# Causal attention in a fused layer: fp32r masks, and pv and sums of two neighbouring quads done together behind the scores of both

### Which function is being tuned?

```python
xn = _layernorm(x)
# attention
qkv = einsum('bsd,ed->bse', xn, w_qkv) + b_qkv           # 16 heads, head size 32
q, k = rope(q), rope(k)
scores = einsum('bhqd,bhkd->bhqk', q, k) / sqrt(32)
scores = where(tril(ones((S, S))), scores, finfo.min)
out = einsum('bhqk,bhkd->bhqd', softmax(scores), v)
# feed-forward
gate, up = split(einsum('bsd,hd->bsh', xn, ternary(w_gate_up)), 2)
return x + attn + einsum('bsh,dh->bsd', rms_norm(silu(gate) * up), ternary(w_proj))
```

### What does the change do?

The masks, the identity beside them and the zeros become fp32r (made in fp32 and copied), where they were bf16. The negated maximum is split in two fp32r parts instead of three bf16 ones and turned by fp32 transposes. pv and TensorE's sums no longer stand in each slot: those of quads q-1 and q (q odd) are issued together at the end of slot q, and an even last quad of a group stands alone. The fold moves from the slot after next, behind its first score, to the end of the slot before. BY_PE now holds the diagonal quad of every group and one more of each of groups 4 to 7; GpSimd adds no diagonal quads, and closes a group's sum behind its last full quad. The banks of pv and sums are cleared by an fp32r matmul with zeros in the groups whose first quad there is diagonal.

```diff
-    K["identb"] = sb("identb", [P, P], BF16)
-    K["mask_q"] = sb("mask_q", [P, P], BF16)
-    K["mask_k"] = sb("mask_k", [P, P], BF16)
+    K["identr"] = sb("identr", [P, P], F32R)
+    K["mask_q"] = sb("mask_q", [P, P], F32R)
+    K["mask_k"] = sb("mask_k", [P, P], F32R)
-    K["zeros"] = sb("zeros", [P, G], BF16)
+    K["zeros"] = sb("zeros", [P, P], F32R)
     K["const_step"] = ctx.enter_context(nc.semaphore("const_step"))
     K["const_ready"] = ctx.enter_context(nc.semaphore("const_ready"))
...
+            for to, frm in ((K["identr"], K["ident"]), (K["mask_q"], upper), (K["mask_k"], lower),
+                            (K["zeros"], blank)):
+                own.step(pool.tensor_copy(to[:, :], frm[:, :]))
...
     RING = 6
     BANKS = 2
     MX_BANKS = 3
-    BY_PE = {0: (0,), 3: (2,), 4: (2,), 5: (2, 4), 6: (2, 4), 7: (2, 4, 6)}
+    BY_PE = {0: (0,), 1: (1,), 2: (2,), 3: (3,), 4: (2, 4), 5: (2, 5), 6: (3, 6), 7: (3, 7)}
     COPY_AT = 2
-    NEGATE_STEPS = 3
+    NEGATE_STEPS = 1
     FOLD_LAG = 2
     ROWS = 3 * HD
-    MROWS = 3
+    MROWS = 2
     LOADS = 7 * DMA
     LAST_HEAD_GROUPS = 4
...
     by_pool = [q not in BY_PE.get(g, ()) for g, q in quads]
     pooled_groups = [g for g in range(NG) if any(p for p, quad in zip(by_pool, quads) if quad[0] == g)]
     summed_groups = sorted(BY_PE)
+    last_pooled = {g: max(q for q in range(g) if q not in BY_PE[g]) for g in pooled_groups}
     def pool_quads(n):
...
         return closing(n - FOLD_LAG)
+    def paired(n):
+
+        g, q = quads[n % QUADS]
+        if q % 2 == 0:
+            return [n] if q == g else []
+        return [n - 1, n]
+
     rows_at = {}
     for n in range(2 * QUADS):
         if ended(n):
             at = n + 2
-            while folded(at) or at in rows_at:
+            while folded(at) or folded(at + 1) or at in rows_at:
                 at += 1
             rows_at[at] = ended(n)
     assert max(rows_at) < 2 * QUADS
...
         pt = [sb(f"p{b}", [P, TPG, G], F32) for b in range(RING)]
         pmax = [sb(f"pmax{b}", [P, TPG, NG], F32) for b in range(2)]
         gmax = [sb(f"gmax{b}", [P, TPG], F32) for b in range(2)]
-        rest = sb("rest", [P, TPG], F32)
-        nm = [sb(f"nm{b}", [P, TPG, MROWS], BF16) for b in range(2)]
+        nm = [sb(f"nm{b}", [P, TPG, MROWS], F32R) for b in range(2)]
         acc = [sb(f"acc{b}", [P, 2, G], F32) for b in range(2)]
         accs = [sb(f"accs{b}", [P, G], F32) for b in range(2)]
         ot = [sb(f"ot{b}", [P, G], F32) for b in range(2)]
...
                 last = pe.matmul(mx[c % MX_BANKS][:, 0:w], qst[b][0:ROWS, q], kst[b][0:ROWS, kc * G:kc * G + w],
                                  start=True, stop=not diag)
                 if diag:
-                    last = pe.matmul(mx[c % MX_BANKS][:, w - P:w], K["identb"][:, :], K["mask_q"][:, :],
+                    last = pe.matmul(mx[c % MX_BANKS][:, w - P:w], K["identr"][:, :], K["mask_q"][:, :],
                                      start=False, stop=True)
                 last.then_inc(mx_ready, 1)
...
                 pe.wait_ge(nm_ready, gg + 1)
                 for t in range(TPG):
-                    last = pe.matmul(misc[0:MROWS, t * P:(t + 1) * P], nm[g % 2][:, t, :], K["identb"][:, :],
-                                     start=True, stop=True)
+                    last = pe.transpose(misc[0:MROWS, t * P:(t + 1) * P], nm[g % 2][:, t, :].bitcast(F32),
+                                        K["ident"][:, :])
                 last.then_inc(nmt_ready, 1)
             def scores(m, r, b, quad, j, gg):
...
                 last = pe.matmul(bank[:, w], kst[b][0:ROWS + MROWS, kb * P:(kb + 1) * P],
                                  qst[b][0:ROWS + MROWS, g * G + w.start:(g + 1) * G], start=True, stop=not diag)
                 if diag:
-                    last = pe.matmul(bank[:, w.start:w.start + P], K["identb"][:, :], K["mask_k"][:, :],
+                    last = pe.matmul(bank[:, w.start:w.start + P], K["identr"][:, :], K["mask_k"][:, :],
                                      start=False, stop=True)
                 last.then_inc(st_ready, 1)
+            def clear(bank):
+
+                pe.matmul(bank[:, :], K["zeros"][:, :], K["zeros"][:, :].unsqueeze(1).to_broadcast([P, TPG, P]),
+                          start=True, stop=False, skip_group_check=True)
+
+            def clear_banks(i, n, b, quad, gg):
+
+                g, q = quad
+                if q == g and q == BY_PE[g][0]:
+                    pe.wait_ge(sums_copied, nth(summed_groups, i, b, g) + 1)
+                    clear(sums)
+                if q == g and q == 0:
+                    pe.wait_ge(o_copied, gg + 1)
+                    clear(pv)
+
             def per_quadrant(bank, r, quad, weights, first):
                 g, q = quad
-                if first and g == 0:
-
-                    pe.matmul(bank[:, :], K["zeros"][:, 0:P], K["zeros"][:, :], start=True, stop=False,
-                              skip_group_check=True)
                 for j in range(TPG):
                     w = width(quad, j)
                     last = pe.matmul(bank[j * HD:(j + 1) * HD, w], weights(j), pt[r % RING][:, j, w],
-                                     start=(first and g > 0), stop=(q == g), skip_group_check=True)
+                                     start=(first and q < g), stop=(q == g), skip_group_check=True)
                 return last
             def add_exps(i, n, r, b, quad):
                 g, q = quad
                 pe.wait_ge(p_ready, TPG * (n + 1))
-                if q == BY_PE[g][0]:
-
+                if q == BY_PE[g][0] and q < g:
                     pe.wait_ge(sums_copied, nth(summed_groups, i, b, g) + 1)
                 last = per_quadrant(sums, r, quad, lambda j: K["ones_hd"][:, :], q == BY_PE[g][0])
                 if q == BY_PE[g][-1]:
...
                 g, q = quad
                 pe.wait_ge(p_ready, TPG * (n + 1))
-                if q == 0:
+                if q == 0 and g > 0:
                     pe.wait_ge(o_copied, gg + 1)
                 last = per_quadrant(pv, r, quad, lambda j: vh[b][:, TPG * q + j, :], q == 0)
                 last.then_inc(pv_done, 1)
...
                         if c == 0:
                             pe.wait_ge(qkv_loaded[h % 2], LOADS * (i + 1 + h // 2))
                         max_chunk(2 * MAXES * i + p, h % 2, c)
+                        if j == TPG - 1:
+                            clear_banks(i, n, b, quad, gg)
                         if j == TPG - 1 and n in rows_at:
                             h, g = rows_at[n]
                             misc_free()
                             last_misc = ("rows", group0 + h * NG + g)
                             turn_maxima(last_misc[1], g)
-                        if j == 1 and not by_pool[n % QUADS]:
-                            add_exps(i, quad0 + n, n, b, quad)
-                        if j == 0 and folded(n):
-                            h, g = folded(n)
-                            misc_free()
-                            last_misc = ("fold", group0 + h * NG + g)
-                            fold_group(i, h, last_misc[1], g)
                         if j == TPG - 1 and folded(n):
                             turn_group(last_misc[1])
-                    values(quad0 + n, n, b, quad, gg)
+                    for m in paired(n):
+                        mb, mquad = m // QUADS, quads[m % QUADS]
+                        if not by_pool[m % QUADS]:
+                            add_exps(i, quad0 + m, m, mb, mquad)
+                        values(quad0 + m, m, mb, mquad, group0 + mb * NG + mquad[0])
+                    if folded(n + 1):
+                        h, g = folded(n + 1)
+                        misc_free()
+                        last_misc = ("fold", group0 + h * NG + g)
+                        fold_group(i, h, last_misc[1], g)
                 misc_free()
                 last_misc = ("fold", group0 + 2 * NG - 1)
                 fold_group(i, 1, last_misc[1], NG - 1)
...
             def adds(quad):
                 g, q = quad
-                return 4 if q == g else 1 if q == 0 else 2
+                return 1 if q == 0 else 2
             def negate(own, gg, g):
...
                     pool.wait_ge(nmt_ready, gg - 1)
                 pool.sem_inc(pool_gate, 1)
                 own.step(pool.tensor_copy(parts[:, :, 0], m[:, :]))
-                own.step(pool.tensor_tensor(rest[:, :], m[:, :], parts[:, :, 0], ALU.subtract))
-                pool.sem_inc(pool_gate, 1)
-                own.step(pool.tensor_copy(parts[:, :, 1], rest[:, :]))
-                pool.tensor_tensor(parts[:, :, 2], rest[:, :], parts[:, :, 1], ALU.subtract).then_inc(nm_ready, 1)
+                pool.tensor_tensor(parts[:, :, 1], m[:, :], parts[:, :, 0].bitcast(F32),
+                                   ALU.subtract).then_inc(nm_ready, 1)
             own = Own(pool, pool_step)
             for g in range(LAST_HEAD_GROUPS):
...
```

(32 more changed lines are left out.)

### What did one profiled run look like?

One profiled execution on the slowest core, in us unless ns is written; L12 is line 12 of the kernel. 1 busy time (PEld: TensorE's weight loads), 2 busy tenths in 40 slices (PEclk: granted clock), 3 DMA queues, 4 the chain that ended last, 5 costly groups with the idle time before them and its releaser, 6 DMA issues.

```text
span 3710.3 us, 68032 instructions
## 1 busy us (share of the span) xinstructions
PE 3369.2 (91%) x19569; PEld 1918.1 (52%) x19569; DVE 2339.2 (63%) x4058; ACT 1794.7 (48%) x3487; POOL 2220.2 (60%) x1917
## 2 busy tenths in 40 slices
PE   4767669999999799999999999999999999999998
PEld 3555548888888544444444444444444444444444
DVE  6888853333333376766766767767666676676776
ACT  3444433333333155555555555555555555555555
POOL 3454532222222177867768768777786776876877
PEclk9888879999999799999999999999999999999999
DMA  4747473111111502020120220202202112022020
GB/s 173 231 161 231 164 258 110 46 45 45 45 45 45 125 1 52 1 53 22 32 53 1 52 53 1 52 2 53 52 1 53 32 22 53 1 52 53 1 52 7
DMA packets 245959, 235.19 MB, mean 63 GB/s; under 512 B 203680, under 2 KB 203680, under 8 KB 234528
## 3 DMA queue, kind: packets, MB, share of 16 engines
q1 hardware_dynamic: 245600, 230.98, 22.5%
HBM read 142.87 MB, written 88.08 MB: 62 GB/s over the span
## 4 chain that ended last, share of the span: by engine, by line
PE 45%; POOL 12%; issue 4%; ACT 3%; DVE 1%; POOLq 1%; DMA 0%; ACTq 0%; DVEq 0%; SPq 0%
PE st L977 15%; PE pv L993 12%; POOL acc L1237 9%; PE mx L954 9%; PE sums L993 4%; ACT p L1120 2%; PE misc L1030 2%; POOL accs L1290 2%; PE misc L1038 1%; PE st L980 1%; PE mx L957 1%; DVE pmax L1166 1%; PE misc L965 0%; DMA vh<-v_heads 0%; POOL rest L1251 0%
## 5 line engine op out<-in xcount | busy, mean ns | idle before, releaser
L1166 DVE TENSOR_REDUCE pmax<-mx 128x1 f32<-128x512 f32 (+3 forms) x2352 | 1424.1, 641 | 714.4 <-PE mx L954 572.1
L1120 ACT ACTIVATE p<-st 128x512 f32<-128x512 f32 (+3 forms) x2308 | 1195.1, 563 | 1044.0 <-PE st L977 777.1
L1237 POOL TENSOR_TENSOR acc<-acc,p 128x1024 f32<-128x1024 f32 (+2 forms) x832 | 1301.2, 1564 | 132.8 <-POOL acc L1237 102.3
L977 PE MATMUL st<-qst,kst 99*128 99x512 f32 (+3 forms) x2308 | 1022.4, 444 | 58.9 <-issue 26.1
L954 PE MATMUL mx<-kst,qst 96*128 96x512 f32 (+3 forms) x2352 | 938.5, 404 | 26.7 <-DMA vh<-v_heads 23.6
L977 PEld LDWEIGHTS st<-qst,kst 99*128 99x128 f32 x2308 | 437.6, 190 | 910.5 <-ACT p L1120 769.7
L993 PE MATMUL pv<-p,vh 128*32 128x512 f32 (+3 forms) x4608 | 619.7, 568 | 0.0
L954 PEld LDWEIGHTS mx<-kst,qst 96*128 96x128 f32 x2352 | 460.8, 196 | 63.2 <-issue 24.6
L669 PE MATMUL gu<-m_x_hi,wt 128*128 128x512 f32 x1024 | 399.8, 390 | 24.5 <-DMA wt<-w_ternary 24.5
L670 PE MATMUL gu<-m_x_lo,wt 128*128 128x512 f32 x1024 | 399.5, 390 | 0.0
L1237 POOL TENSOR_TENSOR acc<-p 128x1024 f32<-128x1024 f32 x112 | 265.9, 2375 | 147.4 <-ACT p L1120 142.4
(11 more groups left out here) (123 smaller groups left out, 3762.4 us busy)
## 6 DMA issues: line engine op xcount, KB each, us to landing
qst<-qk_split SPq DMA_DIRECT2D x51, 512.0 KB, 7.9
kst<-qk_split SPq DMA_DIRECT2D x51, 512.0 KB, 13.2
qk_split<-e_hi SPq DMA_DIRECT2D x64, 256.0 KB, 2.0
qk_split<-e_lo SPq DMA_DIRECT2D x64, 256.0 KB, 2.2
wq<-w_mlp SPq DMA_DIRECT2D x9, 1536.0 KB, 9.5
w_ternary<-wqo SPq DMA_DIRECT2D x8, 1536.0 KB, 6.5
wt<-w_ternary SPq DMA_DIRECT2D x7, 1536.0 KB, 22.1
xg<-x SPq DMA_DIRECT2D x9, 1024.0 KB, 12.2
```

What stands on the lines that cost most here:

```text
L977: last = pe.matmul(bank[:, w], kst[b][0:ROWS + MROWS, kb * P:(kb + 1) * P], qst[b][0:ROWS + MROWS, g * G + w.start:(g + 1) * G], start=Tru ...
L1120: act.activation(pt[r % RING][:, j, w], st[(TPG * r + j) % BANKS][:, w], ACT.Exp, scale=SCALE).then_inc(p_ready, 1)
L1166: dve.reduce_max(pmax[g % 2][:, t, kc:kc + 1], mx[c % MX_BANKS][:, 0:w], axis=AX.X).then_inc(mx_read, 1)
L1237: own.step(pool.tensor_tensor(out, a, b, ALU.add))
```

### How fast was the old version?

| what | value |
|---|---|
| time, median of 3 runs (lowest, highest) | 3709.22 us (3709.18, 3710.91) |
| the profiled execution's own time, its span | 3712.33 us, 3710.3 us |
| attention, stretch 1065 to 3700 us: PE, ACT, DVE, POOL busy | 2497.47, 1388.70, 1727.23, 1854.08 of 2635.00 us |
| granted TensorE clock in that stretch | 0.98 |

### What was predicted before the run?

It took TensorE, ScalarE and GpSimd to end the attention loop's waits in turn; 8 us a head from GpSimd and 2 from pairs and masks made 160 over 16 heads, 3709 - 160 = 3550 us, 8 in 10 between 3455 and 3650.

### Did it help?

The kernel now needs 0.86% more time.

| | us |
|---|---|
| before, median of 4 runs | 3710.06 |
| after, median of 4 runs (lowest, highest) | 3742.4 (3741.06, 3745.35) |
| ratio, 95% interval | 1.0086 (1.0073 to 1.0099) |

The change makes the kernel slower by 32 us. Up to 1120 us of the span the two traces agree; the difference lies in the attention loop.

The account below looks back on a forecast made before the run.

Parts of the forecast that it names:

- GpSimd's relief: Attention loop: taking all diagonal quads from GpSimd was to keep 8 of 22 us a head.
- pairs and masks: Attention loop: pairs and mode changes beside masks were to gain 2 us a head.
- the sums on TensorE: Attention loop: TensorE was to pay about the same number of sums matmuls, behind pv, with no cost booked.
- Of the 22 us I expect 8 to be kept: GpSimd's adds and closing sums, 11.7% and 2.4% of the chain, about 22 us a head; 8 expected as gain.
- TensorE pays about the same number of sums matmuls, behind pv: TensorE's sums after the diagonal quads leave GpSimd: about as many matmuls, placed behind pv, no price given.
- The prediction's rival: Attention loop: long blocks, longer pairs with sums and GpSimd's adds make it end at 3740 us; slower given 0.07.
- each pair with sums is 1 us longer: Rival's reason, pairs of quads on TensorE: each pair that holds sums takes 1 us more.
- the long blocks starve ScalarE: Rival's reason: blocks of 3 to 4 us, pv and sums of two quads, leave ScalarE and VectorE dry.
- GpSimd's full adds pace the late groups: Rival's reason: in the late groups GpSimd's adds of full quads still set the pace; no separate size given.

### Why was the prediction wrong?

It said 3550 us, between 3455 and 3650, with 0.89 on faster; the kernel takes 3742.4 us, 0.86% more than before. The main cause, as measured in TensorE's order of before: the change moves the sums of the diagonal quads from GpSimd, which made them beside TensorE almost for nothing (with them left out the time falls by 2.8 us), to TensorE, where each of 112 costs 1.00 us. Of these 112.2 us the full quads given back to GpSimd return 50.2 and the pairs 30.4. Steps that were measured one by one, each against the step before (the median of before was 3710.1 to 3711.3 in the runs that were taken beside them):

| step | us |
|---|---|
| masks in fp32r, maxima in two parts (within the interval) | -3.6 |
| GpSimd's diagonal adds taken away, nothing in their place (not clear of noise) | -2.8 |
| the diagonal quads of groups 1 to 7 summed by TensorE | +112.2 |
| five of TensorE's nine full quads a head given back to GpSimd | -50.2 |
| sums moved to the end of the slot, fold one score and one maximum forward (intervals overlap) | +5.8 |
| pairs | -30.4 |
| sum, 3711.3 to 3742.4 | +31.0 |

Of the forecast gain of 160 us, 128 stood on GpSimd's relief, which gave 2.8; 32 stood on pairs and masks, which gave 30.4 and 3.6; the sums on TensorE, put at nothing, cost 62.

The table is one way from before to after, and the steps do not add up in the same way in another order. With the masks alone the kernel takes 3707.7 us; the new share of quads between TensorE and GpSimd alone adds 59.2 us, the new order of TensorE's work alone (pairs, sums at the end, earlier fold) adds 99.3, and both together add 34.7. So the price of the sums is shown in the order of before; within the pairs it was not measured.

- **The step that failed: "Of the 22 us I expect 8 to be kept".** GpSimd's adds and closing sums held 14% of the chain of waits, 22 us a head, and the prediction booked a good third of it, 128 us in all, as time that ends with the adds. With the diagonal adds taken away and put nowhere, the kernel took 3704.9 us against 3707.7: 2.8 us. The chain follows one path; the time shows that another, on which TensorE's matmuls hold most of the chain once the adds are gone, was just as long. The sign came with a small edit: with the masks alone the adds' share fell from 13.7 to 7.2% and the time by 3.6 us.
- **"TensorE pays about the same number of sums matmuls, behind pv" put no price in the sum at all.** They are 1536 instead of 1280 (12 quads a head for 10), and a diagonal quad costs TensorE as much as a full one, as the times of its four quadrant blocks of 512, 384, 256 and 128 columns show: 0.97 us together, against 0.99 to 1.00 for four of 512. They run side by side, and the widest sets the time. The Trainium skill, TensorEngine Tiling (Array Packing), Key Properties, says that tiles work independently and in parallel; these durations agree. On GpSimd the same narrowing does pay, 1.28, 1.00, 0.74 and 0.46 us an add. So the share gave TensorE the quads whose narrowness saves it nothing: +112.2 us, and -50.2 for the 80 full quads given back (0.63 us each), +62 where the sum had 0.
- **The pairs were sized rightly in sum, in part by luck.** 0.1 to 0.2 us was forecast for each of some 12 pairs a head, and nothing for pairs with sums; with the pairs alone undone the kernel took 3772.75 us, 30.4 more, or 0.12 us for each of 16. But only 8 of the 16 hold no sums, and what pairs with and without sums gain apart was not measured. And the forecast took them for independent of the share, and they are not: with the share of before, the new order took 3807.0 us, and 3734.6 with the fold at its place of before, against 3707.7 without pairs. In both, at the places looked at, a fold waited 1.4 to 1.6 us for GpSimd's closing add, and TensorE then ran at 1.2 GHz for a while (granted clock 0.50 and 0.64 in the stretches behind). The kernel after pays some of this too: its mean granted clock is 0.957 against 0.961 before, about 32 us more at the lower level, worth at most 16 us. So undoing the share alone would not have rescued the change; the pairs with the new share give back half of what the share costs.
- **The prediction's rival had the time, 3740 us, and one of its three reasons.** That each pair with sums is 1 us longer is close to what the sums cost, 1.00 us a diagonal quad. That the long blocks starve ScalarE is true of single waits (idle times of 2.9 to 3.0 us instead of 1.2) and not of their sum: from 1610 to 3690 us ScalarE waits 684.8 us for unmasked scores after, 677.1 before and 672.8 with the pairs undone, and without the pairs the kernel is slower. That GpSimd's full adds pace the late groups was not tried.

Left open: what the sums cost within the pairs, what the sums' new place and the fold's new place each have in the +5.8 us, and what the pairs are worth with the share of before once no fold waits for GpSimd and the clock does not fall.

### What carries over to other kernels?

An engine's share of the chain of waits is no forecast of what its relief gives (here 7.2 to 13.7% of the attention loop, and 2.8 us); ask how long the next path is, or take the work away for one run and look. Before work is moved to the engine that paces the loop, price it there by its own shape: here narrow blocks that run side by side cost as much as the widest of them. And changes that meet at the same wait are to be measured together as well as one by one, since here each of two parts alone cost more than both together.

### What did the hardware show?

- The first score matmul behind a block of fp32 quadrant matmuls takes 0.43 to 0.45 us in the chains shown, before, after and in two of the runs, and a later one that follows a maximum matmul mostly 0.23 to 0.25: 0.2 us for each such change. The Trainium skill, TensorEngine Tiling (Array Packing), Key Properties, says that a change of the tiling mode drains TensorE; the rows agree with it, but no run here separates the tiling from the change of type that goes with it.
- In the two places looked at, TensorE stopped for 1.38 and 1.59 us before a fold, and 3.4 and 6.8 us at half the granted clock followed. From 1610 to 3690 us the kernel with the masks alone has 6 such falls of the clock, with 41 us at the lower level; the kernel with the share of before in the new order has 35, with 195 us. Over the span that is 175 us more at the lower level, and it took 99 us longer; its waits of TensorE for GpSimd's closing add are 48.2 us against 3.6 from 1610 to 3690 us. That the waits brought the falls fits these places; it was not tested apart.
